# Squared lengths of queries and keys as four rows of one f32r product per head

## The edit

The squares of queries and keys, two pairs of heads each, are summed over each head's 64 rows by four f32 products with column tiles of 32 (`squared_lengths`), which leave each head's sum in 32 equal PSUM rows. VectorE turns these into rows of f32r: a high part, a low part, and ones, by factors per partition (`high_rows`, `all_rows`; the factors are made once from the identity by `row_factors`). One f32r product of 32 rows per head and chunk then adds both squared lengths. GpSimd makes no split. A clamp covers the two banks of two heads at once. Shortened diff:

```diff
@@ buffers
         query = sb("query", [P, 3, T])
         key = sb("key", [P, 3, T])
-        sqq = sb("sqq", [P, T])
+        sqq = sb("sqq", [P, 2, T])
         sqk = sb("sqk", [P, 2, T])
-        sqs = [sb("sq_h", [P, 3, T], F32R), sb("sq_l", [P, 3, T], F32R)]
+        qrow = sb("qrow", [P, 2, T], F32R)
+        krow = sb("krow", [P, 2, T], F32R)
+        high = sb("high", [P, 2, T], F32R)
         nsel = sb("nsel", [P, 2, P])
-        quarter = sb("quarter", [P, P], F32R)
-        k2 = sb("k2", [P, 2, 2, NC, 2])
+        head = sb("head", [P, 2, 32])
+        row = sb("row", [P, 4])
+        row_one = sb("row_one", [P, 2])
+        row_any = sb("row_any", [P, 2])
+        row_q = sb("row_q", [P, 2])
...
@@ bank_uses
-            if k == 2 and j + 1 < NQ:
-                names.append(("k2", j + 1))
...
+            if k == 2 and j + 1 < NQ:
+                names += [("q2", j + 1), ("k2", j + 1)]
...
@@ GpSimd
-            nc.gpsimd.memset(quarter[:, :].bitcast(F32), 0.25).then_inc(s_ones, 1)
+            nc.gpsimd.memset(head[:, :, :], 0.0).then_inc(s_ones, 1)
+            pool.wait_ge(s_ones, 2)
+            for v in range(2):
+                nc.gpsimd.memset(head[64 * v:64 * v + 64, v, :], 1.0).then_inc(s_ones, 1)
 
             def squares(j, r):
                 g = 2 * j + r
                 pool.wait_ge(s_pj_free, use["p", j, 3 * r] + 1)
-                if g >= 1:
-                    pool.wait_ge(s_sq, 4 * g)
-                nc.gpsimd.tensor_tensor(sqq[:, :], query[:, g % 3, :], query[:, g % 3, :], ALU.mult).then_inc(s_sq, 1)
+                if j >= 1:
+                    pool.wait_ge(s_pj, use["q2", j - 1] + 1)
+                nc.gpsimd.tensor_tensor(sqq[:, r, :], query[:, g % 3, :], query[:, g % 3, :], ALU.mult).then_inc(s_sq, 1)
...
                 nc.gpsimd.tensor_tensor(sqk[:, r, :], key[:, g % 3, :], key[:, g % 3, :], ALU.mult).then_inc(s_sq, 1)
-                pool.wait_ge(s_sq, 4 * g + 1)
-                if g >= 3:
-                    pool.wait_ge(s_sc, 4 * (g - 2))
-                nc.gpsimd.tensor_copy(sqs[0][:, g % 3, :], sqq[:, :]).then_inc(s_sq, 1)
-                pool.wait_ge(s_sq, 4 * g + 3)
-                nc.gpsimd.tensor_tensor(sqs[1][:, g % 3, :], sqq[:, :], sqs[0][:, g % 3, :].bitcast(F32),
-                                        ALU.subtract).then_inc(s_sq, 1)
@@ TensorE
-            def key_norms(j):
-                n = bank(("k2", j))
-                pe.wait_ge(s_sq, 8 * j + 6)
-                for r in range(2):
-                    for c in range(NC):
-                        i = 2 * (NC * r + c)
-                        m = nc.tensor.matmul(pj[:, n, i:i + 2], sqk[:, r, c * P:(c + 1) * P], nsel[:, 0, 0:64:32],
-                                             start=(i == 0), stop=True, skip_group_check=True)
+            def squared_lengths(j, name, squares):
+                n = bank((name, j))
+                pe.wait_ge(s_sq, 4 * j + 4)
+                for u in range(4):
+                    m = nc.tensor.matmul(pj[32 * u:32 * u + 32, n, :], head[:, u % 2, :], squares[:, u // 2, :],
+                                         start=True, stop=True)
                 m.then_inc(s_pj, 1)
 
             def distances(j, k):
                 g = 2 * j + k // 2
-                pe.wait_ge(s_sq, 4 * g + 4)
-                if 8 * j + 2 * k >= 2:
-                    pe.wait_ge(s_d2, 2 * (8 * j + 2 * k))
+                if k == 0:
+                    pe.wait_ge(s_pj_free, use["k2", j] + 1)
                 halves = [slice(64 * v, 64 * v + 64) for v in range(2)]
                 for i in range(2):
-                    for part in range(2):
-                        for v in range(2):
-                            nc.tensor.matmul(sc[:, i, v, :], quarter[halves[v], :], sqs[part][halves[v], g % 3, :],
-                                             start=(part == 0), stop=False)
+                    c = 2 * k % NC + i
+                    if 8 * j + 2 * k >= 2:
+                        pe.wait_ge(s_d2, 8 * j + 2 * k + i - 1)
+                    for v in range(2):
+                        u = 2 * (g % 2) + v
+                        nc.tensor.matmul(sc[:, i, v, :], krow[32 * u:32 * u + 32, j % 2, c * P:(c + 1) * P],
+                                         qrow[32 * u:32 * u + 32, j % 2, :], start=True, stop=False)
...
@@ TensorE, step: key_norms(j + 1) goes; at the end of slot 2, after turn(b + 1)
+                if k == 2 and j + 1 < NQ:
+                    squared_lengths(j + 1, "q2", sqq)
+                    squared_lengths(j + 1, "k2", sqk)
@@ VectorE
-            def key_norms(j):
-                nc.vector.tensor_copy(k2[:, j % 2, :, :, :].rearrange("p r c v -> p (r c v)"),
-                                      pj[:, bank(("k2", j)), 0:4 * NC]).then_inc(s_pj_free, 1)
...
+            rows = {"q2": (0, qrow, row_q[:, 0:1], row_one[:, 1:2], row_q[:, 1:2]),
+                    "k2": (1, krow, row_any[:, 1:2], row_one[:, 0:1], row[:, 3:4])}
+
+            def high_rows(j, name):
+                h, out, factor, one, low = rows[name]
+                nc.vector.tensor_scalar(high[:, h, :], pj[:, bank((name, j)), :], factor, one,
+                                        ALU.mult, ALU.add).then_inc(s_high, 1)
+
+            def all_rows(j, name):
+                h, out, factor, one, low = rows[name]
+                dve.wait_ge(s_high, 2 * j + h + 1)
+                if j >= 2:
+                    dve.wait_ge(s_sc, 8 * (j - 1))
+                nc.vector.scalar_tensor_tensor(out[:, j % 2, :], pj[:, use[name, j] % 3, :], low, high[:, h, :].bitcast(F32),
+                                               ALU.mult, ALU.subtract).then_inc(s_pj_free, 1)
 
             def distances(j, k):
                 s, r = j % 2, k // 2
-                if k == 0:
-                    dve.wait_ge(s_pj_free, use["k2", j] + 1)
                 if j >= 2:
                     dve.wait_ge(s_added, 12 * (j - 2) + 6 * r + 6)
                 for i in range(2):
                     c = 2 * k % NC + i
                     dve.wait_ge(s_sc, 8 * j + 2 * k + i + 1)
-                    for v in range(2):
-                        nc.vector.tensor_scalar(w[:, s, 2 * r + v, c, :], sc[:, i, v, :], k2[:, s, r, c, v:v + 1], 0.0,
-                                                ALU.add, ALU.max).then_inc(s_d2, 1)
+                    nc.vector.tensor_scalar(w[:, s, 2 * r:2 * r + 2, c, :], sc[:, i, :, :], 0.0, None,
+                                            ALU.max).then_inc(s_d2, 1)
@@ VectorE, step: right after distances(j, k)
+                if k == 3 and j + 1 < NQ:
+                    high_rows(j + 1, "k2")
+                    all_rows(j + 1, "k2")
@@ VectorE, step: at the end of slot 2
+                if k == 2 and j + 1 < NQ:
+                    high_rows(j + 1, "q2")
+                    all_rows(j + 1, "q2")
@@ ScalarE
-                    act.wait_ge(s_d2, 16 * j + 2 * (4 * r + 3) + v + 1)
+                    act.wait_ge(s_d2, 8 * j + 4 * r + 4)
```

More of the change, by code:

```diff
@@ L154, in build_attention @@
         s_sq = sem("s_sq")
+        s_row = sem("s_row")
+        s_high = sem("s_high")
         s_sc = sem("s_sc")
@@ L431, in step @@
                     weighted_values(j - 1, 0)
-                if k == 2 and j + 1 < NQ:
-                    key_norms(j + 1)
                 if k == 2 and q == 2 and b >= 1:
@@ L447, in tensor @@
             pe.wait_ge(s_in, 16 * N_IN)
-            pe.wait_ge(s_ones, 2)
+            pe.wait_ge(s_ones, 4)
             for j in range(-1, NQ):
@@ L493, in projection, with row_factors @@
                     nc.vector.tensor_scalar(gT[:, 2 * q + r, :], source, bias, None, ALU.add).then_inc(s_pj_free, 1)
-            def key_norms(j):
-                nc.vector.tensor_copy(k2[:, j % 2, :, :, :].rearrange("p r c v -> p (r c v)"),
-                                      pj[:, bank(("k2", j)), 0:4 * NC]).then_inc(s_pj_free, 1)
+            def row_factors():
+                dve.wait_ge(s_ident, 16)
+                nc.vector.tensor_reduce(row[:, :], ident[:, :].rearrange("p (u r) -> p r u", u=4)[:, 0:4, :],
+                                        AX.X, ALU.add).then_inc(s_row, 1)
+                dve.wait_ge(s_row, 1)
+                nc.vector.tensor_tensor(row_one[:, :], row[:, 0:4:2], row[:, 1:4:2], ALU.subtract).then_inc(s_row, 1)
+                nc.vector.tensor_tensor(row_any[:, :], row[:, 0:4:2], row[:, 1:4:2], ALU.add).then_inc(s_row, 1)
+                nc.vector.tensor_scalar(row_q[:, 1:2], row[:, 1:2], 0.25, None, ALU.mult).then_inc(s_row, 1)
+                dve.wait_ge(s_row, 3)
+                nc.vector.tensor_scalar(row_q[:, 0:1], row_any[:, 0:1], 0.25, None, ALU.mult).then_inc(s_row, 1)
+                dve.wait_ge(s_row, 5)
+            rows = {"q2": (0, qrow, row_q[:, 0:1], row_one[:, 1:2], row_q[:, 1:2]),
[11 more added lines that the diff above has]
+                                               ALU.mult, ALU.subtract).then_inc(s_pj_free, 1)
```

(5 more changed lines are left out.)

## What the kernel has to compute

```python
q2 = jnp.sum(Q * Q, axis=-1)
k2 = jnp.sum(K * K, axis=-1)
qk = jnp.einsum('hbtd,hbsd->hbts', Q, K)
d2 = q2[..., :, None] + k2[..., None, :] - 2.0 * qk
dist = jnp.sqrt(jnp.maximum(d2, 0.0))
...
W = jnp.power(EPS + dist, -2)
W = W / (EPS + jnp.sum(W, axis=-1, keepdims=True))
A = jnp.einsum('hbts,hbse->hbte', W, V)
H = G * A
```

## The kernel as it stood

| | |
|---|---|
| time, median of 3 | 1534.47 us (1534.38 to 1539.09) |
| the profiled execution: time | 1535.58 us |
| the profiled execution: span | 1533.8 us |
| TensorE (PE) busy | 1460.3 us, 95% |
| ScalarE (ACT) busy | 1035.5 us, 68% |
| VectorE (DVE) busy | 989.5 us, 65% |
| GpSimd (POOL) busy | 819.6 us, 53% |

### Its profile

How to read it: one execution, slowest core, us unless ns; L and a number is a source line. 1 busy time by engine, 2 the same in 40 slices (tenths; PEclk the granted TensorE clock), 3 DMA queues, 4 the chain that set the end, 5 groups by cost and what they waited for, 6 DMA issues and landing times.

```text
span 1533.8 us, 18468 instructions
## 1 busy us (share of the span) xinstructions
PE 1460.3 (95%) x6704; PEld 809.2 (53%) x6704; DVE 989.5 (65%) x2083; ACT 1035.5 (68%) x831; POOL 819.6 (53%) x681
## 2 busy tenths in 40 slices
PE   6999999999999999999999999789999999999974
PEld 4544554545545444454454445346666666666643
DVE  4766766766676677567667666664466575675664
ACT  1789868977978878878968987934454555555531
POOL 5578878879879978987987888730000000000000
PEclk8999999999999999999999999999999999999995
DMA  3001011001001101101001001532011010010100
GB/s 108 1 15 23 15 28 37 15 16 49 16 16 29 35 16 29 36 15 29 22 21 36 16 15 36 142 130 99 1 63 56 7 63 29 35 62 1 63 7 7
DMA packets 45851, 55.16 MB, mean 36 GB/s; under 512 B 13824, under 2 KB 32512, under 8 KB 44608
## 3 DMA queue, kind: packets, MB, share of 16 engines
q1 hardware_dynamic: 45760, 53.97, 11.7%
HBM read 49.11 MB, written 4.85 MB: 35 GB/s over the span
## 4 chain that ended last, share of the span: by engine, by line
POOL 44%; PE 36%; issue 12%; DVE 6%; DMA 1%; POOLq 0%; SPq 0%; ACT 0%; DVEq 0%
POOL wsum L297 17%; PE y L1040 14%; PE z L74 11%; POOL wsum L294 9%; POOL sq_l L286 5%; POOL hT L303 5%; POOL sqk L280 4%; POOL sqq L276 2%; POOL sq_h L284 2%; DVE w L510 2%; PE sc L376 1%; PE sc L371 1%; PE tb L976 1%; PE av L389 1%; PE pj L74 1%
## 5 line engine op out<-in xcount | busy, mean ns | idle before, releaser
L510 DVE TENSOR_SCALAR w<-sc,k 128x512 f32<-128x512 f32 x512 | 348.8, 743 | 148.3 <-PE sc L376 120.1
L596 ACT ACTIVATE w<-w 128x2048 f32<-128x2048 f32 x128 | 237.6, 1904 | 194.4 <-DVE w L510 194.0
L297 POOL TENSOR_TENSOR wsum<-wsum,w 128x512 f32<-128x512 f32 x256 | 328.5, 1283 | 20.1
L878 ACT ACTIVATE hr<-z,b 128x512 f32<-128x512 f32 x256 | 175.6, 686 | 238.1 <-PE z L74 238.0
L1040 PE MATMUL y<-hr,w 128*128 128x512 f32 x512 | 261.5, 593 | 0.0
L376 PE MATMUL sc<-query,key 64*128 64x512 f32 x1024 | 243.9, 595 | 0.0
L389 PE MATMUL av<-w,vt 128*64 128x512 f32 x1024 | 236.8, 605 | 6.6 <-DVE gT L517 4.8
L600 ACT ACTIVATE w<-w 128x2048 f32<-128x2048 f32 x128 | 240.3, 1901 | 0.4
L604 ACT ACTIVATE w<-w 128x2048 f32<-128x2048 f32 x128 | 239.8, 1897 | 0.0
L74 PE MATMUL z<-xs_h,w_h 128*128 128x512 f32 x256 | 201.4, 787 | 0.1
L294 POOL TENSOR_TENSOR wsum<-w 128x512 f32<-128x512 f32 x128 | 164.4, 1284 | 8.8 <-ACT w L604 8.8
(11 more groups left out here) (166 smaller groups left out, 2167.5 us busy)
## 6 DMA issues: line engine op xcount, KB each, us to landing
hT<-head_recips SPq DMA_DIRECT2D x64, 256.0 KB, 4.0
rb<-routing SPq DMA_DIRECT2D x8, 2048.0 KB, 7.2
w<-in_W SPq DMA_DIRECT2D x16, 256.0 KB, 4.9
xa<-in_X SPq DMA_DIRECT2D x8, 256.0 KB, 4.2
xc<-in_X SPq DMA_DIRECT2D x8, 256.0 KB, 2.8
x<-xc SPq DMA_DIRECT2D x8, 256.0 KB, 4.0
out<-prod SPq DMA_DIRECT2D x8, 256.0 KB, 2.3
x<-x SPq DMA_DIRECT2D x1, 1792.0 KB, 10.6
```

The lines of the kernel that those rows point to most:

```text
L297: nc.gpsimd.tensor_tensor(wsum[:, u, :], wsum[:, u, :], w[:, j % 2, u, c, :], ALU.add).then_inc(s_added, 1)
L510: nc.vector.tensor_scalar(w[:, s, 2 * r + v, c, :], sc[:, i, v, :], k2[:, s, r, c, v:v + 1], 0.0, ALU.add, ALU.max).then_inc(s_d2, 1)
L596: nc.scalar.activation(w[:, j % 2, u, :, :], w[:, j % 2, u, :, :], ACT.Sqrt).then_inc(s_sqrt, 1)
L878: nc.scalar.activation(hr[:, n % HR, :], z[:, n % 2, :], ACT.Relu, bias=b1[:, n % NU:n % NU + 1]).then_inc(S["hr"], 1)
```

## On the chip

The edit saved 3.2% of the run time.

| | before | after |
|---|---|---|
| time, median | 1536.03 us (4 runs) | 1486.61 us (4 runs) |
| ratio of the times | | 0.9675, interval 0.9657 to 0.9694 |
| span of the profiled execution | 1533.8 us | 1484.6 us |
| TensorE busy | 1460.3 us | 1423.0 us |
| VectorE busy | 989.5 us | 1022.3 us |

The kernel is faster by 3.25%, about 49 us, inside the range, with the median 11 us above the value that was forecast.

What follows compares the result with a forecast made beforehand. TensorE was taken as the limit: 1.85 us saved and 0.1 us added per period, net 1.75 us, times 32 periods 56 us, plus a few microseconds of clamp waits. Forecast 1476 us, range 1458 to 1502 us.

Steps and rivals of the forecast that it cites:

- TensorE sets the pace: In the attention, TensorE is the limit: busy 198.08 of 200 us, against 165.36 ScalarE, 169.18 GpSimd and 137.12 VectorE.
- The price of the remaining products: In each slot, halving the f32r squared-length products leaves about 0.57 of 1.03 us, saving 0.46 us, or 1.85 us a period.
- The squared lengths by column-tiled f32 products: Per period, two sets of column-tiled f32 products take 1.98 us, replacing sixteen small key-norm products of 1.88 us: plus 0.1 us.
- The waits: On TensorE, a few microseconds of waits for the clamps can go as well.
- The others have room: GpSimd loses the split; VectorE gains about 1.5 us a period, idling nearly ten; ScalarE, 25 us per period, may take a little back.
- The way that was feared: On TensorE, 32-row products don't overlap, saving nothing, and its key-row wait adds 0.5 us a period: 1550 us; slower 0.06.

## Afterwards

### Why the prediction was right in its direction, and where it missed

**What was measured, and its main cause.** The kernel went from 1536.0 to 1486.6 us. The main cause is that TensorE, which is busy for 198 to 199 of 200 us of the attention before and after, has fewer f32r products to make: 256 pairs instead of 512 in 128 slots. Their share of TensorE's time up to the last distances fell by 48.4 us. With each of the new products issued twice, and nothing else changed, the kernel took 1544.0 us, so all of the gain was gone. With GpSimd's cast and subtraction put back into the changed kernel, at 171.93 us busy in 200, it took 1493.4 us: 43 of 49 us stayed.

**TensorE sets the pace: right.** The prediction took TensorE for the limit because it was the fullest engine. The chain of waits of the kernel before put 44% of the span on GpSimd. That was no measure of what GpSimd's relief is worth: 6.8 us by that run. GpSimd was busy for 169 of 200 us there, and its idle time ended with queries that VectorE reads out of TensorE's products, so it is likely that a chain followed back over GpSimd's work also goes at TensorE's pace. The page's row of the kernel before:

```profile
L276 POOL TENSOR_TENSOR sqq<-query 128x512 f32<-128x512 f32 x64 | 66.6, 1041 | 155.4 <-DVE query L487 155.3
```

**The price of the remaining products: the step that missed.** The prediction took 0.57 us for the two pairs of a slot that are left, as if products over 32 rows cost what those over 64 rows do, and so saved 0.46 us a slot or 59 us in all. It didn't ask what alternating between them costs. Measured were 0.66 us, and the f32 products over 64 rows behind them rose from 1.81 to 1.92 us. A slot saved 0.26 us by these typical lengths, the 128 slots 37.9 us by the sum of starts (48.4 less 10.5; the slots of before have some slow ones at the beginning). The runs show that the cause is the change of tile height between the two groups. With the same products read over 64 rows (they then add two heads' lengths) the slot was at 0.56 and 1.81 us and the kernel at 1461.1 us, 25.5 us lower. With the 32-row tiles placed in other quarters of the rows nothing moved (1487.5 us). And with the number of the small products doubled, each further pair cost 0.235 us, what a pair over 64 rows costs. So the surplus of 0.2 us isn't a price of the small products but of one more change of height, once a slot. The Trainium skill, TensorEngine Tiling (Array Packing), Key Properties, says that "Changing tiling mode (not just tile) drains the TensorE". By that rule a slot that goes from 128 rows to 32 and to 64 pays for one more change than one that goes from 128 to 64. The traces agree: the surplus stands at the change from 32 to 64 rows alone. From the last f32r pair to the first f32 pair it was 0.32 us instead of 0.23, and from that to the next 0.53 instead of 0.43, while the first f32r pair behind products over 128 rows took 0.34 us over 32 rows and 0.33 over 64.

**The squared lengths by column-tiled f32 products: right.** Forecast was 1.98 us a period against 1.88 before; measured 1.86 us, since the second set follows on the first. The sum over the attention went from 60.9 to 59.9 us, instead of up by 3 us.

**The waits: under-sized.** The prediction gave "a few microseconds". TensorE's waits fell by 11.1 us, most of them for clamps, 11.9 us of which stood in the kernel before. This made up for a part of what the change of height took, and the prediction hadn't worked it out; that the time came as near to the forecast as 11 us is in part luck. What ended these waits is only partly known. Six of those for clamps, about 1.1 us each, stood in the kernel before right behind four VectorE instructions of the layer norm that took 3.0 us beside GpSimd's split and the four clamps after them. Without the split the same four took 1.6 us. With the clamps single again, and even with one wait for all clamps of a slot, the kernel took 1487.9 us. With the split back on GpSimd the layer norm's four took 3.0 us again, but one slot per batch grew by 0.35 us only, where 1.1 us stood before.

**The others have room: right.** The prediction let VectorE, GpSimd and ScalarE stay off TensorE's way. VectorE got busier, 150.49 us in 200, and TensorE hardly waits for it: two single clamps instead of a double one, 154.02 us in 200, cost about 1 us, which is within the runs' uncertainty. The double clamp was guessed at 1.3 us and measured at 1.22. TensorE waited once for the key rows ahead of the distances, 1.46 us at the very start, and once, 1.5 us, ahead of the first values; never later. About 0.4 us a batch went to another of its results, 2.2 us in all. ScalarE took nothing back, at 167.65 us in 200. The way that was feared, no overlap of products on 32 rows, didn't come: with their number doubled a further pair cost 0.235 us.

### What to carry to other kernels

On TensorE, count the changes of tile height as well as the products: a group of small products over 32 rows between groups over 128 and 64 rows cost 0.2 us more than one over 64 rows, for four products as for eight. Each head's rows in a half of 64 rows, with zeros in the unused ones, may be the cheaper form here, if the data can be laid out so. Only the time of TensorE's part is measured, 1461 us; what the layout would cost VectorE is not. A chain of waits that runs over one engine while another is full says little about the worth of relieving the first: put that engine's work back alone and look.

### What the runs showed of the hardware

- f32r products of 512 columns over 32 rows run side by side, two at a time, at 0.235 us a pair, as over 64 rows. Four f32 products with column tiles of 32 took 0.89 to 0.99 us.
- With 128-row products around them, two pairs of f32r products and four f32 products took 0.56 + 1.81 us if all had 64 rows, and 0.66 + 1.92 us if the first had 32, at a granted clock of 1.00 both times. The 0.2 us lay at the change from 32 to 64 rows: 0.32 instead of 0.23 us ahead of the first 64-row pair, 0.53 instead of 0.43 us behind it.
- Four VectorE instructions that scale 128 x 128 f32 from SBUF to SBUF took 1.59 us with GpSimd idle behind the first of them, and 3.00 us beside GpSimd's cast and subtraction. A single one took between 0.33 and 1.46 us. The Trainium skill, Advanced Engine Details and Errata, Mode Summary, says that the second VectorE port to SBUF is shared with GpSimd, so that GpSimd's instructions and those of VectorE that use both ports block each other. The rows agree as far as VectorE was held up; GpSimd's cast and subtraction took 0.61 and 1.29 us there, and 0.61 and 1.28 us where no layer norm ran beside them.
- In the kernel before TensorE waited 3.13 us for GpSimd at the start, and the granted clock from 15 to 30 us was 0.68 on average, between the levels of 1.2 and 2.4 GHz; its first slot took 4.95 us instead of 2.84. After the change the wait was 1.52 us, the clock stayed at 1.00, and the first slot took 2.58 us. The wait's length alone doesn't tell the clock: with the 32-row tiles in other places TensorE waited 1.16 and then 1.47 us there, against 1.52 and 1.46 us in the changed kernel, and the clock of the same stretch was 0.89. The first line is of the kernel before, the second of the changed one (stretch, busy times, granted clock, DMA share, GB/s):

```profile
15.00:30.00 15.00, 11.87 (x43) 8.71 (x43) 3.88 (x6) 3.06 (x2) 14.54 (x10) 0.68 0.04 12
```

```profile
15.00:30.00 15.00, 12.02 (x57) 6.07 (x57) 10.47 (x14) 3.06 (x2) 12.60 (x8) 1.00 0.05 15
```
